# Causal attention's values and row sums in 32-column tiles, four at a time, and eight places for streamed weights

**Trace summary.** The page is one execution under the profiler, slowest core; times in us unless marked ns, Lnnn a source line. Parts: engine busy times, 40 slices in busy tenths (PEclk is TensorE's granted clock), DMA queues, the critical chain, the costliest instruction groups (busy, mean ns, idle before and its releaser), DMA issues.

```text
span 1423.7 us, 19525 instructions; the slowest of 8 cores (1418.0 to 1423.7 us)
## 1 busy us (share of the span) xinstructions
PE 1379.5 (97%) x6752; PEld 585.9 (41%) x6752; DVE 637.3 (45%) x977; ACT 579.8 (41%) x638; POOL 152.7 (11%) x241
## 2 busy tenths in 40 slices
PE   4998999999999999999999999999999999899999
PEld 1343444444444444444444443344433344333444
DVE  7888623532561795333565226432154311343214
ACT  5675032032033343333356554545444444444451
POOL 0000000000000005540121001210012200112000
PEclk8999999999999999999999999999999999999999
DMA  9413895584653456750576129871189721697414
GB/s 269 150 60 97 255 275 118 158 198 127 193 160 55 141 147 190 253 181 0 93 109 97 60 74 176 135 104 45 60 160 150 99 67 45 144 193 106 76 45 104
DMA packets 64477, 183.89 MB, mean 129 GB/s; under 512 B 7408, under 2 KB 7536, under 8 KB 60800
## 3 DMA queue, kind: packets, MB, share of 16 engines
q0 software_dynamic: 29792, 73.41, 30.2%
q1 hardware_dynamic: 34592, 109.24, 25.0%
HBM read 214.08 MB, written 20.97 MB: 165 GB/s over the span
## 4 chain that ended last, share of the span: by engine, by line
PE 89%; DMA 4%; DVE 3%; issue 2%; ACT 2%; SPq 0%; DVEq 0%; ACTq 0%; POOLq 0%
PE PS L840 16%; PE PS L825 16%; PE PS L697 15%; PE PS L725 14%; PE PS L876 9%; PE PS L795 8%; PE PS L857 5%; PE PS L789 4%; DMA WR<-wa 4%; PE PS L642 1%; DMA X<-x 1%; PE PS L645 1%; PE PS L769 1%; PE PS L661 0%; DVE YF L1171 0%
## 5 line engine op out<-in xcount | busy, mean ns | idle before, releaser
L1087 ACT ACTIVATE PT<-PS,NBP 128x2048 bf16<-128x2048 f32 x96 | 188.6, 1964 | 206.8 <-PE PS L857 206.6
L697 PE MATMUL PS<-H,W1B 128*128 128x512 bf16 x1024 | 234.1, 385 | 16.4 <-ACT H L970 8.1
L840 PE MATMUL PS<-H,WR 128*128 128x512 bf16 x1024 | 237.5, 379 | 6.8 <-DMA WR<-wa 3.4
L825 PE MATMUL PS<-Y,BR 128*128 128x512 fp8e4 x1024 | 233.4, 379 | 0.0
L725 PE MATMUL PS<-Y,W2B 128*128 128x512 bf16 x1024 | 222.8, 379 | 0.5 <-DVE X L1244 0.5
L976 ACT ACTIVATE Y<-PS,CO 128x512 bf16<-128x512 f32 x128 | 87.0, 686 | 269.5 <-PE PS L697 269.4
L697 PEld LDWEIGHTS PS<-H,W1B 128*128 128x128 bf16 x1024 | 99.6, 99 | 142.9 <-issue 31.1
L1093 ACT ACTIVATE PT<-PS,NBP 128x1024 bf16<-128x1024 f32 (+3 forms) x128 | 94.5, 789 | 142.6 <-PE PS L857 142.6
L605 POOL DMA_DIRECT2D WR<-wa x158 | 83.4, 528 | 626.1 <-PE PS L840 566.9
L840 PEld LDWEIGHTS PS<-H,WR 128*128 128x128 bf16 x1024 | 98.0, 98 | 126.3 <-issue 15.2
L725 PEld LDWEIGHTS PS<-Y,W2B 128*128 128x128 bf16 x1024 | 99.7, 98 | 121.4 <-issue 1.6
(11 more groups left out here) (114 smaller groups left out, 1015.9 us busy)
## 6 DMA issues: line engine op xcount, KB each, us to landing
WR<-wa POOLq DMA_DIRECT2D x158, 256.0 KB, 5.2
ZI<-w2l POOLq DMA_DIRECT2D x16, 1024.0 KB, 7.3
BR<-w SPq DMA_DIRECT2D x32, 512.0 KB, 3.5
x1sp<-X SPq DMA_DIRECT2D x4, 2048.0 KB, 7.2
XO<-x1sp SPq DMA_DIRECT2D x32, 256.0 KB, 7.6
out<-XO SPq DMA_DIRECT2D x32, 256.0 KB, 6.3
TI<-fc1q SPq DMA_DIRECT2D x12, 512.0 KB, 6.6
TT<-fc1s SPq DMA_DIRECT2D x12, 512.0 KB, 8.1
```

Source lines behind the costliest of these rows:

```text
L697: mm = e.matmul(bank(c, i % 4), c.W1B[:, 1024 * g + 128 * fo:1024 * g + 128 * (fo + 1)], hs(c, s, g, 1), start=(g == 0), stop=(g == NCH - 1))
L825: mm = e.matmul(pb, c.BR[:, 4096 * (b % 2) + 128 * g:4096 * (b % 2) + 128 * (g + 1)], c.Y1[:, W * g:W * (g + 1)], start=(g == 0), stop=(g ...
L840: mm = e.matmul(pb, wt[:, 128 * g:128 * (g + 1)], rhs, start=(g == 0), stop=(g == NCH - 1))
L1087: e.activation(out=c.PT[:, 2048 * (t % 2):2048 * (t % 2 + 1)], in_=c.PS[:, 0:2048], func=AF.Exp, scale=0.125, bias=c.NBP[:, p:p + 1]).then ...
```

**Old kernel.**

- time, median of 3: 1424.44 us
- profiled execution: 1425.27 us
- span of its slowest core: 1423.7 us
- TensorE busy: 1379.5 us, 97%
- VectorE, ScalarE, GpSimd busy: 637.3, 579.8, 152.7 us
- values and sums (L876), matmuls of the largest group: 127.6 us, 536 matmuls
- scores (L857): 86.7 us, 640 matmuls
- wait for weights by L840: 3.4 us (FFN), 3.8 us (projection)

**Computes.**

```python
# layer 0: attention with a softmax over a single head, and a dequantized FFN with silu
xn = layernorm(x)
x = x + attn0(xn) + ffn0(xn)
# layer 1: 16 heads of 64, causal, and an FFN with weights rounded to 4-bit exponent, 3-bit mantissa
xn = layernorm(x)
q, k, v = split(einsum('btc,hdc->bhtd', xn, w_qkv))
dots = einsum('bhtd,bhsd->bhts', q, k) * 64 ** -0.5      # causal mask
attn = softmax(dots)
a = einsum('bhts,bhsd->bhtd', attn, v) @ w_proj.T + b_proj
h = relu(xn @ w1.T + b1)                                 # 1024 -> 4096
x = x + a + quantize(quantize(h) @ quantize(w2).T + quantize(b2))
```

**Modification.** The values are computed by matmuls with 32 columns of V as weights: four of them, on the four column tiles of the array, write the four quarters of one PSUM bank (`v` is the half of a head, `h` the head). The row sums are computed by matmuls of their own with a weight of 32 columns of ones. In the first quarter each key block has four of them; later each has two, the first block on column tiles 0 and 1, the second on 2 and 3, so that the sums stand in two halves that VectorE adds after ScalarE has swapped them into place. V is stored without ones, its features and the projection's rows reordered on the host. The streamed weights have eight places, and the projection of a quarter may begin one group later than before.

```diff
-        if t - 3 in ends:
-            ready.append(ends[t - 3])
+        if t - 4 in ends:
+            ready.append(ends[t - 4])
...
-            for h in range(2):
-                o = 2048 * (t % 2) + 1024 * b + 512 * h
-                mm = e.matmul(bank(c, 4 + h, lo, W - lo), v_ones(c, kb, p, h), c.PT[:, o + lo:o + 512],
-                              start=(kb == 0), stop=(kb == 4 * s + 3))
+            for v in range(2):
+                for h in range(2):
+                    o = 2048 * (t % 2) + 1024 * b + 512 * h
+                    r = 64 * v + 32 * h
+                    e.matmul(c.PS[r:r + 32, 2048 + lo:2560], v_block(c, kb, p)[:, r:r + 32], c.PT[:, o + lo:o + 512],
+                             start=(kb == 0), stop=(kb == 4 * s + 3))
+        for b in range(2):
+            kb = k + b
+            lo = max(0, 128 * (kb - 4 * s))
+            for v in (range(2) if s == 0 else [b]):
+                for h in range(2):
+                    o = 2048 * (t % 2) + 1024 * b + 512 * h
+                    r = 64 * v + 32 * h
+                    mm = e.matmul(c.PS[r:r + 32, 2560 + lo:3072], c.ON[:, :], c.PT[:, o + lo:o + 512],
+                                  start=(kb == 0 or s > 0 and k == 0),
+                                  stop=(kb == 4 * s + 3 or s > 0 and k == 4 * s + 2))
...
-A_SLOTS = [a % 4 for a in range(156)] + [4, 5, 0, 1]
+A_PLACES = 8
...
-    for a in range(4):
+    for a in range(A_PLACES):
         load_a(a)
...
+    def swap(u):
+        e.wait_ge(c.sCP, u + 1)
         if u >= 1:
             e.wait_ge(c.sNM, u)
+        for r in (0, 64):
+            e.copy(out=c.RR[r:r + 64, :], in_=c.US[64 - r:128 - r, :]).then_inc(c.sLS, 1)
+
+    def recip(u):
+        e.wait_ge(c.sSM, u + 1)
+        e.activation(out=c.RR[:, :], in_=c.RR[:, :], func=AF.Ln, scale=2.0 ** (LN_SHIFT - (u < NP))
                      ).then_inc(c.sLR, 1)
...
-        e.tensor_copy(out=c.CB[0:64, :], in_=c.PS[0:64, 2048:2560])
-        e.tensor_copy(out=c.CB[64:128, :], in_=c.PS[64:128, 2560:3072]).then_inc(c.sCP, 1)
+            e.wait_ge(c.sSM, u)
+        e.tensor_copy(out=c.CB[:, 512 * (u % 2):512 * (u % 2 + 1)], in_=bank(c, 4))
+        e.tensor_copy(out=c.US[:, :], in_=bank(c, 5)).then_inc(c.sCP, 1)
+
+    def add_sums(u):
+        e.wait_ge(c.sCP, u + 1)
+        e.wait_ge(c.sLS, 2 * u + 2)
+        e.tensor_tensor(out=c.RR[:, :], in0=c.US[:, :], in1=c.RR[:, :], op=ALU.add).then_inc(c.sSM, 1)
```

More of the change, by code:

```diff
@@ L38 @@
     "sQT", "sVE", "sQE", "sNS", "sNT", "sNR", "sNB", "sNA",
-    "sR0", "sR1", "sR2", "sR3", "sR4", "sR5", "sB0", "sB1", "sFT", "sFE",
-    "sVO", "sSC", "sEX", "sMK", "sPV", "sCP", "sLR", "sNM",
+    "sR0", "sR1", "sR2", "sR3", "sR4", "sR5", "sR6", "sR7", "sB0", "sB1", "sFT", "sFE",
+    "sVO", "sSC", "sEX", "sMK", "sPV", "sCP", "sLS", "sSM", "sLR", "sNM",
     "sXL0", "sXL1", "sXL2", "sXL3", "sXT", "sOT", "sXO", "sOU0", "sOU1", "sOU2", "sOU3",
@@ L116 @@
 PJ_GAP = 1
-VCUT = 86
 HELD = 8
@@ L164, in build_nc @@
     c.BR = at("BR", 8192, FP8, RW + 8 * KB)
-    c.WX = at("WX", 2048, BF16, RW + 8 * KB)
+    c.WX = at("WX", 4096, BF16, RT)
+    c.US = at("US", 512, F32, RT + 8 * KB)
+    c.CB = at("CB", 1024, F32, RT + 10 * KB)
     c.AO = at("AO", 8192, BF16, RW + 16 * KB)
@@ L180, in build_nc @@
     c.ZI = at("ZI", 4096, F32, RX + 48 * KB)
-    c.VB = at("VB", 192 * (128 - VCUT), BF16, RT)
     c.LN = at("LN", 3072, F32, RP)
@@ L187, in build_nc @@
     c.RR = at("RR", 512, F32, RP + 8 * KB)
-    c.CB = at("CB", 512, F32, RP + 10 * KB)
     c.XO = at("XO", 10240, F32, RX)
@@ L192, in build_nc @@
     c.YF = at("YF", 8192, F32, RY)
-    c.VA = at("VA", 192 * VCUT, BF16, RY)
+    c.VA = at("VA", 16384, BF16, RY)
     off = [SM]
@@ L215, in build_nc @@
     c.TRI = small("TRI", 128, BF16, 2)
+    c.ON = small("ON", 32, BF16, 2)
     assert base + off[0] <= nc.sbuf_usable_end, off[0]
@@ L235, in build_nc @@
         c.sSP = [c.sSP0, c.sSP1, c.sSP2, c.sSP3]
-        c.sR = [c.sR0, c.sR1, c.sR2, c.sR3, c.sR4, c.sR5]
+        c.sR = [c.sR0, c.sR1, c.sR2, c.sR3, c.sR4, c.sR5, c.sR6, c.sR7]
         c.sB = [c.sB0, c.sB1]
@@ L294, in over, with v_block @@
     return ap.unsqueeze(1).broadcast_to([128, k, W])
[L297 to L309, removed]
+def v_block(c, kb, p, n=1):
+    o = 128 * (8 * kb + p)
+    return c.VA[:, o:o + 128 * n]
 def ao(c, s, p):
@@ L314, in ao @@
     return c.AO[:, o:o + W]
-A_SLOTS = [a % 4 for a in range(156)] + [4, 5, 0, 1]
-def a_turn(a):
-    return A_SLOTS[:a + 1].count(A_SLOTS[a])
+A_PLACES = 8
 def a_weights(c, a):
-    b = A_SLOTS[a]
+    b = a % A_PLACES
     return c.WR[:, 1024 * b:1024 * (b + 1)] if b < 4 else c.WX[:, 1024 * (b - 4):1024 * (b - 3)]
@@ L589, in pool_program @@
     e.wait_ge(c.sLD, ld(7, 9))
-    for t, n in ((c.VA, VCUT), (c.VB, 128 - VCUT)):
-        e.memset(bass.AP(t, 64, [[192 * n, 128], [192, n], [1, 64]]), 1.0).then_inc(c.sVO, 1)
+    e.memset(c.ON[:, :], 1.0).then_inc(c.sVO, 1)
     e.wait_ge(c.sSP[3], 16)
@@ L604, in load_a @@
         i = a_order[a]
-        e.dma_start(out=a_weights(c, a), in_=c.wa[128 * i:128 * (i + 1), :]).then_inc(c.sR[A_SLOTS[a]], 16)
-    for a in range(4):
+        e.dma_start(out=a_weights(c, a), in_=c.wa[128 * i:128 * (i + 1), :]).then_inc(c.sR[a % A_PLACES], 16)
+    for a in range(A_PLACES):
         load_a(a)
-    na = 4
+    na = A_PLACES
     for n, x in enumerate(order):
[L611 to L616, removed]
+        if x[0] != "f2" and na < 160:
             e.wait_ge(c.sFT, n + 1)
@@ L619, in pool_program @@
             na += 1
-        if x[0] == "pj" and x[1] == 3 and x[2] < 2:
-            e.wait_ge(c.sFT, n + 1)
-            load_a(158 + x[2])
 def pe_program(c, e):
@@ L833, in work @@
         if q == 0:
-            e.wait_ge(c.sR[A_SLOTS[a]], 16 * a_turn(a))
+            e.wait_ge(c.sR[a % A_PLACES], 16 * (a // A_PLACES + 1))
             if kind == "pj" and i == 0:
@@ L868, in pv @@
             e.wait_ge(c.sCP, u)
-            e.wait_ge(c.sLR, 3 * u - 1)
         for b in range(2):
@@ L884, in pe_program @@
         work(x)
-    e.wait_ge(c.sVO, 2)
+    e.wait_ge(c.sVO, 1)
     for t in range(len(gr)):
@@ L1030, in ev_v @@
         kb, q = 4 * s + tt, 4 * half
[L1031 to L1036, removed]
+        ins = e.copy(out=v_block(c, kb, q, 4), in_=bank(c, n % 4))
         ins.then_inc(c.sVE, 1)
@@ L1064, in act_program, with last_of_unit @@
     gr, pre, per, post, order = c.plan
-    def recip(u):
+    def swap(u):
+        e.wait_ge(c.sCP, u + 1)
         if u >= 1:
             e.wait_ge(c.sNM, u)
-        e.activation(out=c.RR[0:64, :], in_=c.PS[64:128, 2048:2560], func=AF.Ln, scale=2.0 ** LN_SHIFT
+        for r in (0, 64):
[3 more added lines that the diff above has]
+        e.activation(out=c.RR[:, :], in_=c.RR[:, :], func=AF.Ln, scale=2.0 ** (LN_SHIFT - (u < NP))
                      ).then_inc(c.sLR, 1)
-        e.activation(out=c.RR[64:128, :], in_=c.PS[0:64, 2560:3072], func=AF.Ln, scale=2.0 ** LN_SHIFT
-                     ).then_inc(c.sLR, 1)
-        e.wait_ge(c.sLR, 3 * u + 2)
+        e.wait_ge(c.sLR, 2 * u + 1)
         e.activation(out=c.RR[:, :], in_=c.RR[:, :], func=AF.Exp, scale=-1.0, bias=con(c, c.KSH)
                      ).then_inc(c.sLR, 1)
+    def last_of_unit(t):
+        if t < 0:
+            return None
+        s, p, k = gr[t]
+        return 8 * s + p if k == 4 * s + 2 else None
     e.wait_ge(c.sNB, 4)
@@ L1079, in act_program @@
     e.wait_ge(c.sZS[1], 16 * 8)
-    for t in range(len(gr) + 1):
+    for t in range(len(gr) + 2):
         if t < len(gr):
@@ L1095, in act_program @@
                                  scale=0.125, bias=c.NBP[:, p:p + 1]).then_inc(c.sEX, 1)
[L1096 to L1100, removed]
+        u = last_of_unit(t - 1) if t <= len(gr) else None
+        if u is not None:
+            swap(u)
+        u = last_of_unit(t - 2)
+        if u is not None:
+            recip(u)
 def dve_program(c, e):
@@ L1424, in take_out @@
         if u >= 1:
-            e.wait_ge(c.sNM, u)
-        e.tensor_copy(out=c.CB[0:64, :], in_=c.PS[0:64, 2048:2560])
-        e.tensor_copy(out=c.CB[64:128, :], in_=c.PS[64:128, 2560:3072]).then_inc(c.sCP, 1)
+            e.wait_ge(c.sSM, u)
[5 more added lines that the diff above has]
+        e.tensor_tensor(out=c.RR[:, :], in0=c.US[:, :], in1=c.RR[:, :], op=ALU.add).then_inc(c.sSM, 1)
     def divide(u):
@@ L1432, in divide @@
             e.wait_ge(c.sFT, order.index(("pj", s - 2, NCH - 1)) + 1)
-        e.wait_ge(c.sCP, u + 1)
-        e.wait_ge(c.sLR, 3 * u + 3)
-        e.tensor_tensor(out=ao(c, s, p), in0=c.CB[:, :], in1=c.RR[:, :], op=ALU.mult).then_inc(c.sNM, 1)
+        e.wait_ge(c.sLR, 2 * u + 2)
+        e.tensor_tensor(out=ao(c, s, p), in0=c.CB[:, 512 * (u % 2):512 * (u % 2 + 1)], in1=c.RR[:, :],
+                        op=ALU.mult).then_inc(c.sNM, 1)
     def bound(q):
@@ L1472, in dve_program @@
         if u is not None:
+            add_sums(u)
+        u = last_of_unit(t - 3)
+        if u is not None:
```

(5 more changed lines are left out.)

**Predicted.** The prediction took TensorE's own work to bound the second layer's attention and FFN. From 1424 us it took 6 (tiles) and 7 (places), about 1411, somewhat less if the mode change hides; forecast 1409 us, range 1392 to 1424.

**Outcome.** The kernel needs nearly the same time, 0.22% less.

The changed kernel takes 1421.9 us, median of 19 runs (1425.89 us before, also 19). The ratio to the kernel before is 0.9978, 95% interval 0.9971 to 0.9985: 2 to 4 us faster. In a few executions of every kernel one die runs slower, and the ratios leave those out while the medians count them. Forecast were 1409 us, 1392 to 1424.

What follows compares the result with a forecast made beforehand.

Steps and rivals of the forecast that it cites:

- TensorE's own work sets the time in the last stage, and four tiles of 32 columns stream together: Second layer's attention and FFN: TensorE waits only 7.2 us; a full group's values and sums take three slots, 0.65 us.
- The strongest way to the other side: Values and sums: tiles stream only two by two, groups lose 0.43 us each, 1475 us; slower by over 2% got 0.14.
- Some 0.1 us per group for entering and leaving the tiles' mode: Values and sums on TensorE: each group pays some 0.1 us for the tile mode, as eight 64-column tiles had shown.
- The tiles' net gain: Values and sums: 96 full groups win 11 us, net 10 us overall; loads of twelve small weights may eat 4.
- Groups at the causal mask's triangle: Values and sums: 24 first-half groups win 0.06 us, 24 second-half lose 0.05, 16 first-quarter groups lose 0.1 each.
- The longer chain on ScalarE and VectorE: Copies, addition, Ln and Exp come one group later with slack; behind 32 matmuls at the end, 0 to 1 us may show.
- Eight places cover the late transfers, 7 us: Streamed weights in the second layer's attention and FFN: eight places instead of four remove TensorE's waits for weights, 7 us.

**Why the prediction was wrong.**

- **TensorE's own work sets the time in the last stage, and four tiles of 32 columns stream together: right.** Twelve small matmuls take 0.76 us where four full ones took 0.87. Waits left out, the matmuls of values and sums take 110.1 us on most cores instead of 119.4, summed over the timeline from each group's first start to the next other matmul. The strongest way to the other side, tiles that stream two by two and cost 60 us, did not happen.
- **Some 0.1 us per group for entering and leaving the tiles' mode: right.** Three slots of 0.216 us are 0.65, and 0.76 was measured, 0.11 us more. It was not hidden, for which the forecast of 1409 us had allowed 2 us below its own sum of 1411. The Trainium skill's page "TensorEngine Tiling (Array Packing)", section "Key Properties", says that a change of tiling mode drains TensorE. The trace agrees in that each visit costs those 0.11 us; it doesn't show the drain itself.
- **The tiles' net gain, put at 10 us less 4 for the loads of small weights, so 6 us: right in kind, a little low.** With the last quarter's residual loaded late on both sides and nearly equal waits, a core's last stage takes 707.4 us with the tiles and 716.1 without, 8.7 us less. Groups at the causal mask's triangle came as forecast: 0.77 to 0.71 us for its first half, 0.34 to 0.38 for its second, and in the first quarter 0.77 to 0.87. The small weight loads cost little.
- **The longer chain on ScalarE and VectorE, 0 to 1 us at the end: right, 0.** No core shows a wait of TensorE for it before the last projection.
- **The way to the other side, 1475 us:** its own terms make 1477 (1424 + 60 - 7); nothing hangs on it.
- **"Eight places cover the late transfers, 7 us": wrong, and this is the step that failed.** The weights no longer come late, but nothing was won by it: with the tiles and the old four places the kernel took 1419.73 us (ratio 0.9966), with eight places 1421.9 us (0.9978). In the stretches where projections are interleaved, the DMA engines are busy all the time (1.04 in the windows of 1250 to 1260 us). They carry streamed weights, the residual's tiles in and the output's tiles out. Weights fetched earlier take nothing from that sum, and TensorE then waited for the residual: a residual load took 10.5 us there with eight places and 9.3 us with four (medians, averaged over the cores); on one core VectorE waited 16.5 us for such loads in the third stretch where it had been 2.2 us before, and TensorE 5.5 us behind that. When the eight loads for the last quarter were moved out of the third stretch, such loads took 6.4 us, that wait went and the kernel took 1415.83 us.
- **The 7 us were also read from one core.** 7.2 us of waits for weights is the slowest core's figure; the eight cores had 1.5 to 7.2 us, 3.9 us in the mean. The prediction took the 7.2 us for the whole.
- **What was not in the sum: a long wait can cost twice.** Around one wait of 3.0 us the granted clock was 0.70 and 0.61 in two windows of 5 us, and the work behind it took 5.8 us in place of 3.0. In the profiled execution with eight places five of eight cores show such a fall in the third stretch, behind waits of 2.0 to 4.0 us; the three of them whose waits can be taken out need 1.6, 1.6 and 2.9 us more for the last stage's work than the 702.7 us of cores without it. The kernel before shows the same in small on one core: a wait of 2.0 us for weights, and 0.93 and 0.73 in the same two windows. The length of the wait alone doesn't decide it: one of 2.6 us in the kernel before, and one of 2.9 us with four places and late residual loads, left every window at 1.00, and what decides is not shown. With the tiles and four places no core had less than 1.00 over 1200 to 1300 us. Over the runs compared, 33% of the cores had a mean clock of at most 0.991 with eight places, 8% with four, and 10% in the kernel before. The slowest of eight cores sets the time, so an event on some cores counts: with eight places a core took 1415.8 us in the mean and the slowest 1420.6, with four 1414.4 and 1418.3, before 1419.4 and 1422.8.

So the main cause of the outcome: the tiles gave about 8.7 us of TensorE's time on a core, but the 7 us forecast from the eight places didn't come. TensorE's waits for transfers and for VectorE in the last stage, 7.8 us a core in the mean before, were to fall and rose to 9.4 us: they moved from weights to residual tiles, in longer pieces, and behind them the clock fell on five of eight cores. So 3 us of the tiles' gain reached the time (2 to 4 by the interval): 1421.9 us. With the old four places it was 5 us (3 to 6), 1419.73 us, and with eight places and the residual's last loads moved out of the third stretch 9 us (6 to 11), 1415.83 us.

The extra waits are not all transfers. With the tiles and four places the six cores whose waits can be compared waited 8.3 to 14.8 us in the last stage, against 7.4 to 10.3 before, 1.6 us more in the mean. Of that, 0.8 us are waits for weights and residual tiles, in stretches whose transfers don't shrink with TensorE's work. The other 0.8 us are waits for VectorE to empty the banks of the FFN's first product: 3.1 us on each of these cores, where all but one had 2.1 us before.

What stays open: some 2 us between the tiles' gain less these waits and the 5 us in the time. In the two profiled executions they lie ahead of the last stage: with four places these six cores spent 7.3 us less in it than before, but entered it 2.0 us later. Cores enter it up to 8 us apart (694 to 702 us in the changed kernel, 697 to 699 before), in work that the change doesn't touch; the kernel before with late residual loads alone shows 695 to 701 us, so I put it to the run and not to the change, but that was not isolated. Whether more places for the residual's tiles, with the same bytes, would also take the wait away was not tried, nor was the moved loads' queue changed alone. The 3 us between eight and four places with late loads lie inside the intervals.

**What to carry to other kernels.**

Before counting a wait for a transfer as gain, add up all bytes that move in that stretch and look at the DMA share in its windows. Where it is at 1, expect what happened here: more places for one stream only made another stream late, and moving loads out of the stretch paid (1421.9 to 1415.83 us). Read such waits on all cores, not on the slowest alone, and look at the granted clock behind a wait of 2 us or more on TensorE. Matmuls with 32 columns of weights, four side by side, were worth their mode change here where they saved more than about 0.1 us of full matmuls per visit.

**What the runs showed of the hardware that I had not expected.**

- Four column tiles of 128 rows and 32 columns, each with its own stream of 512 columns, take 0.22 us for all four: from 1106.24 to 1106.68 us, eight of them in 0.44 us. Their weight loads don't show in the distance of starts.
- On one core a wait of 3.0 us went with a granted clock of 0.70 and 0.61 in two windows of 5 us, and one of 2.0 us in the kernel before with 0.93 and 0.73, while waits of up to 1.4 us at the same place of the same core, with four places, left it at 1.00. Work behind the wait of 3.0 us took 2.8 us more. On another core waits of 2.6 and 2.9 us, in two other kernels, left it at 1.00.
- Residual loads of 256 KB on one core took 11.6 us in the median, one of them 11.77 us, with eight places for weights and all DMA engines busy (share 1.02), 8.5 us with four places (1.00), and 6.1 us when the eight loads for the last quarter were moved out of the stretch (0.96).
